# Counting all edges in the first 28 items of layer 0 of a relational graph network, and three smaller moves

## The edit

- The 64 stages of the count: before, two in each of the first 17 gathered items and one in each of the next 30. After, three in each of the first 8 and two in each of the next 20, and the last 19 have none. Six stage buffers are held in place of four; they share memory with the last layer's weights, which are loaded once layer 0's gathers have arrived.
- In layer 0 the two "tile" items stand behind the first gathered item (tile 2, the largest) in place of ahead of it.
- In layers 0 and 1, the next layer's products of the next-to-last item stand in the middle of the last item's quads ("end"), in place of behind its sum.
- Of the first layer's products, ten tiles in place of eight stand ahead of the x windows (`XHOSTS` says which tiles each part of a window hosts; 39 in all, before 41).
- The splits of an item's quads (`cut`) take numbers that are no power of two.

```diff
-STAGES_HELD = 4
+STAGES_HELD = 6
+STAGES_OF = 8 * (3,) + 20 * (2,)
-XPARTS = (8, 4, 4) + 12 * (2,) + (1,)
+XHOSTS = ((2, 2, 2, 2), (2, 2), (2, 1)) + 11 * ((2,),) + 2 * ((1,),)
+XPARTS = tuple(len(hosts) for hosts in XHOSTS)
...
-    EARLY = 10
+    EARLY = 12
...
-    FIRST_X = T - sum(XPARTS)
+    FIRST_X = T - sum(sum(hosts) for hosts in XHOSTS)
...
         if l == 0:
-            for j in range(KT):
-                made.append(("tile", j, j, j + 1))
-            made += [run for run in (("build", 2, KT, KT + MANY), ("build", 1, KT + MANY, BUILT),
-                                     ("plain", None, BUILT, T)) if run[2] < run[3]]
+            made.append(("build", stage_run(0), 0, 1))
+            made += [("tile", j, 1 + j, 2 + j) for j in range(KT)]
+            n, s = 1, 1 + KT
+            for many, items in itertools.groupby(STAGES_OF[1:]):
+                here = len(list(items))
+                made.append(("build", stage_run(n), s, s + here))
+                n, s = n + here, s + here
+            made += [("plain", None, s, T - 1), ("plain", "end", T - 1, T)]
...
-        w_sb = sb("w_sb", [P, L, KD, RD])
+        w_sb = sb("w_sb", [P, L - 1, KD, RD])
...
-        dense = sb("dense", [P, max(STAGES_HELD * T * SEGS, BLOCK * (GROUP * R + D))])
-        stage = dense[:, 0:STAGES_HELD * T * SEGS].rearrange("p (w t s) -> p w t s", t=T, s=SEGS)
+        shared = sb("shared", [P, KD * RD + max(STAGES_HELD * T * SEGS - KD * RD, BLOCK * (GROUP * R + D))])
+        stage = shared[:, 0:STAGES_HELD * T * SEGS].rearrange("p (w t s) -> p w t s", t=T, s=SEGS)
+        last_w = shared[:, 0:KD * RD].rearrange("p (k n) -> p k n", n=RD)
+        dense = shared[:, KD * RD:]
...
-            return eng.snap(((first * (parts - i) + end * i) >> parts.bit_length()) << 1)
+            whole = 1 << (parts - 1).bit_length()
+            share = round(whole * i / parts)
+            return eng.snap(((first * (whole - share) + end * share) >> whole.bit_length()) << 1)
...
+            after_first = sp.snap(x_total + total)
+            tell_arrived(0, after_first)
+            sp.wait_ge(flushed, 16 * STAGES_OF.count(3) * 3)
+            load_weights(L - 1, last_in)
+            tell_arrived(after_first, sp.snap(x_total + total * L))
...
+                elif g == "end":
+                    def amid():
+                        empty_root((l + 1) * T + T - 2)
+                        empty_products((l + 1) * T + T - 2)
+
+                    one_hots(l, t, before, after_first, amid=amid)
...
             x_tile(8, 0)
             products(7, 1, 0)
+            x_tile(9, 1)
+            products(8, 0, 0)
+            x_tile(10, 0)
+            products(9, 1, 0)
             pe.wait_ge(plan_in, 48)
...
+                elif g == "end" and inner:
+                    add_steps(*steps_here, [None, lambda: products((l + 1) * T + T - 2, 0, l + 1)])
...
             for l in range(L):
                 walk(pe, l, item, close_group)
                 if l < L - 1:
-                    products((l + 1) * T + T - 2, 0, l + 1)
                     transpose_h(l, T - 1)
                     products((l + 1) * T + T - 1, 0, l + 1)
```

More of the change, by code:

```diff
@@ L95, in relational_graph_layers, with stage_run @@
     FAR_T = BLOCK - NEAR
-    MANY = max(0, UNITS // BATCH - (T - KT))
-    BUILT = KT + UNITS // BATCH - MANY
+    BUILDS = len(STAGES_OF)
     ROW_X = T + 1
     PLANS = T + 1 + XWINDOWS + 1
-    FIRST_X = T - sum(XPARTS)
-    TWICE = sum(len(share) for share in SHARES if 2 in share)
+    FIRST_X = T - sum(sum(hosts) for hosts in XHOSTS)
+    def stage_run(n):
+        return STAGES_OF[n], sum(STAGES_OF[:n]) - STAGES_OF[n] * n
     def runs(l):
@@ L123, in runs @@
                 s += 1
-        if s < T:
-            made.append(("plain", None, s, T))
+        made += [("plain", None, s, T - 1), ("plain", "end", T - 1, T)]
         return made
@@ L225, in relational_graph_layers @@
         o_sb = sb("o_sb", [P, D])
-        late = w_sb[:, 1:L, :, :].rearrange("p l k n -> p (l k n)")
+        late = w_sb[:, 1, :, :].rearrange("p k n -> p (k n)")
         rows_f = late[:, 0:CP]
         dst_f = late[:, CP:2 * CP]
-        dst_v = late[:, 2 * CP:3 * CP]
+        dst_v = shared[:, 0:CP]
         spread_hi = dst_v
@@ L233, in relational_graph_layers @@
         reach = dst_f
-        spread = late[:, 3 * CP:4 * CP]
+        spread = shared[:, CP:2 * CP]
         chunk_no = gath_flat[:, 0:CP]
@@ L286, in relational_graph_layers @@
         late_in = sem("late_in")
+        last_in = sem("last_in")
         dve_step = sem("dve_step")
@@ L347, in relational_graph_layers, with w_of @@
         block = ctx.enter_context(nc.Block())
+        def w_of(l, k, a, b):
+            return w_sb[:, l, k, a:b] if l < L - 1 else last_w[:, k, a:b]
         def edge_view(a):
@@ L392, in units_before, with held @@
             return eng.value_load(bplan[0:1, ds(u * BPLAN + 1, 1)], min_val=0, max_val=UNITS * CP)
+        def held(eng, t, of, k):
+            apart = max(of[0], 2)
+            at = (t - KT) % 2 * apart + k if isinstance(t, int) else eng.snap(((t - KT) & 1) * apart + k)
+            return stage[:, ds(at, 1), :, :]
         def column(c, n=1):
@@ L415, in closes, with first_stage @@
             return kind == "dense" and of[1] + of[2] * (s1 - s0) == BLOCKS
-        def stages_before(s):
-            n = min(s, BUILT) - KT
-            return max(0, 2 * n if n <= MANY else n + MANY)
+        def first_stage(t, of):
+            return of[0] * (t - KT) + of[1]
         def walk(eng, l, item, done=None):
@@ L459, in load_x @@
                 sp.dma_start(xin[:, i, :], x[ds((t + i) * P, P), :]).then_inc(x_in[i], 16)
-            with sp.Fori(2, EARLY, 2) as t:
+            with sp.Fori(2, EARLY - 2, 2) as t:
                 for i in range(2):
@@ L469, in _ @@
             sp.dma_start(bplan[0:1, :].rearrange("a (u k) -> a u k", k=BPLAN), bplan_c[0:UNITS, :]).then_inc(plan_in, 16)
+            load_x(EARLY - 2, 0)
+            load_x(EARLY - 2, 1)
             load_x(EARLY, 0)
@@ L472, in _, with load_weights, tell_arrived @@
                 sp.dma_start(root_sb[:, l, :, :], roots[l].rearrange("(k p) e -> p k e", p=P)).then_inc(late_in, 16)
-            for l in range(1, L):
+            def load_weights(l, loaded):
                 for k in range(KD):
-                    sp.dma_start(w_sb[:, l, k, :].rearrange("p (r e) -> p r e", e=D),
-                                 weights[l, :, k * P:(k + 1) * P, :].rearrange("r k e -> k r e")).then_inc(late_in, 16)
+                    sp.dma_start(w_of(l, k, 0, RD).rearrange("p (r e) -> p r e", e=D),
+                                 weights[l, :, k * P:(k + 1) * P, :].rearrange("r k e -> k r e")).then_inc(loaded, 16)
+            for l in range(1, L - 1):
+                load_weights(l, late_in)
             sp.wait_ge(plan_in, 48)
             x_total, _, total, _ = totals(sp)
[L480 to L485, removed]
+            def tell_arrived(first, end):
+                with sp.Fori(first, end, PAIRS) as s:
+                    landed = sp.snap(s * (16 // PAIRS) + 16)
+                    for i in range(SLOTS):
+                        sp.wait_ge(gathered[i], landed)
+                        if i % 2:
+                            sp.sem_inc(arrived, 1)
+            after_first = sp.snap(x_total + total)
[3 more added lines that the diff above has]
+            tell_arrived(after_first, sp.snap(x_total + total * L))
         @block.gpsimd
@@ L577, in _ @@
                                        xrow_t[:, column((chunk + (g - first)) * 2, 4)]).then_inc(rows_ready, 1)
[L578 to L585, removed]
+                    for _ in range(XHOSTS[w][i]):
+                        if n + 1 < T:
+                            h_t_copy(n + 1, (n + 1) % 2)
+                        if n + 3 < T:
+                            rows = min(P, N - (n + 3) * P)
+                            act.dma_start(xin[0:rows, (n + 3) % 2, :],
+                                          x[(n + 3) * P:(n + 3) * P + rows, :]).then_inc(x_in[(n + 3) % 2], 16)
+                        y_take(n, n % 2)
+                        n += 1
             def name_rows(l, t, after_one, ahead=1, after=(None,)):
@@ L636, in load_block, with flush @@
                     "(t p) d -> p t d", p=P)).then_inc(block_in[part], 16)
-            def flush(s, many):
-                w = stages_before(s) if many is None else many * (s - KT) + (2 - many) * MANY
-                stages = many or (2 if s - KT < MANY else 1)
+            def flush(t, of):
+                w = first_stage(t, of)
                 if not isinstance(w, int) or w > 0:
                     act.wait_ge(flushed, w * 16)
-                act.wait_ge(count_taken, (w + stages) * BATCH + 1)
-                for k in range(stages):
-                    held = (w + k) % STAGES_HELD if isinstance(w, int) else act.snap((w + k) & (STAGES_HELD - 1))
+                act.wait_ge(count_taken, (w + of[0]) * BATCH + 1)
```

(55 more changed lines are left out.)

11 lines of the change are left out of this document (5 added, 6 removed).

## The computation

```python
seg = edge_type * N_NODES + dst
def _rgcn_layer(x, W, root, bias, src, dst, seg):
    agg = jax.ops.segment_sum(x[src], seg, num_segments=N_REL * N_NODES)
    agg = agg.reshape(N_REL, N_NODES, -1)
    return jnp.einsum('rnd,rde->ne', agg, W) + x @ root + bias
h = x
for l in range(N_LAYERS - 1):
    h = jax.nn.relu(_rgcn_layer(h, weights[l], roots[l], biases[l], src, dst, seg))
h = jax.nn.sigmoid(_rgcn_layer(h, weights[-1], roots[-1], biases[-1], src, dst, seg))
x = _layernorm(x + h, axis=-1)
```

## Where the time went without the edit

| what | value |
|---|---|
| time, median of 3 (lowest, highest) | 5609.27 us (5604.5, 5611.79) |
| the profiled execution: its time, its span | 5606.81 us, 5604.7 us |
| TensorE busy, mean granted clock | 4754.2 us (85%), 0.937 of full |
| GpSimd busy (its gathers) | 3928.3 us (70%) |
| gathers from ytab: number, busy, idle before them | 3744, 3616.6 us, 1284.9 us, of it 1103.7 "issue" |
| chain that ended last, by engine | PE 39%, POOL 31%, issue 16%, DMA 5% |
| count matmuls L1304 | 884 (two a visit), 228.9 us busy |
| stretch 1300 to 1700 us (layer 0): POOL, PE busy | 303.91, 340.64 of 400 us |
| stretch 2160 to 2280 us (late layer 0): POOL, PE busy | 86.54, 108.86 of 120 us |

### One profiled run, no edit

How to read it: one execution, slowest core, us unless ns; L and a number is a source line. 1 busy time by engine, 2 the same in 40 slices (tenths; PEclk the granted TensorE clock), 3 DMA queues, 4 the chain that set the end, 5 groups by cost and what they waited for, 6 DMA issues and landing times.

```text
span 5604.7 us, 93329 instructions
## 1 busy us (share of the span) xinstructions
PE 4754.2 (85%) x15886; PEld 2896.5 (52%) x15887; DVE 2158.0 (39%) x4917; ACT 506.4 (9%) x1506; POOL 3928.3 (70%) x4072
## 2 busy tenths in 40 slices
PE   7999888888898899778999999888778988876665
PEld 4555545444555555445555555555445555554443
DVE  5111255556555555422233334344322222333333
ACT  2222200000000000000000000000000111111111
POOL 1654477777777777477777766777677777777776
PEclk9999988999999999999999999999998999997778
DMA  5555434555555656556866775555566766654443
GB/s 186 175 167 168 143 107 146 169 168 184 174 195 183 198 187 195 180 174 184 237 203 206 222 222 155 155 165 170 159 193 180 210 182 185 202 159 117 121 121 105
DMA packets 619567, 974.28 MB, mean 174 GB/s; under 512 B 198081, under 2 KB 443469, under 8 KB 619469
## 3 DMA queue, kind: packets, MB, share of 16 engines
q0 software_dynamic: 195072, 532.94, 32.9%
q10 hardware_dynamic: 410612, 428.87, 23.1%
q1 hardware_dynamic: 13785, 11.32, 0.7%
HBM read 728.76 MB, written 244.03 MB: 174 GB/s over the span
## 4 chain that ended last, share of the span: by engine, by line
PE 39%; POOL 31%; issue 16%; DMA 5%; DVE 3%; DVEq 2%; ACTq 2%; ACT 1%; POOLq 1%; SPq 0%
POOL gath L507 31%; PE bank L1238 17%; PE bank L1172 11%; PE bank L1333 6%; DMA gath<-ytab,rowslot 3%; PE bank L1165 2%; PE bank L1304 1%; DMA gath<-in_x,rowslot 1%; PE bank L1352 1%; ACTq L357 1%; DVE hot L911 1%; DVE ystage L995 1%; DVEq L357 1%; DVEq L388 0%; PE bank L1151 0%
## 5 line engine op out<-in xcount | busy, mean ns | idle before, releaser
L507 POOL DMA_INDIRECT gath<-ytab,rowslot x3744 | 3616.6, 966 | 1284.9 <-issue 1103.7
L1238 PE MATMUL bank<-gath,hot 128*128 x9328 | 2521.8, 418 | 603.0 <-SPq L485 452.8
L1238 PEld LDWEIGHTS bank<-gath,hot 128*128 128x128 f32 x9328 | 1822.9, 205 | 1232.5 <-issue 994.6
L911 DVE SCALAR_TENSOR_TENSOR hot<-node_no,base,dst_t 128x256 f32<-128x256 f32 x2142 | 1018.6, 485 | 1871.9 <-PE bank L1238 1836.7
L1172 PE MATMUL bank<-w_sb,h_t 128*128 128x512 f32 x2352 | 1037.5, 594 | 0.0
L1333 PE MATMUL bank<-dense 128*128 128x512 f32 x1568 | 714.2, 608 | 47.0 <-DMA dense<-htab 30.6
L1172 PEld LDWEIGHTS bank<-w_sb,h_t 128*128 128x128 f32 x2352 | 449.4, 191 | 503.1 <-issue 489.0
L507 POOL DMA_INDIRECT gath<-in_x,rowslot x320 | 308.8, 965 | 367.5 <-ACT rowslot L576 279.6
L595 ACT COPY rowslot<-rows_t x936 | 180.8, 193 | 4086.1 <-PE bank L1238 3516.4
L1333 PEld LDWEIGHTS bank<-dense 128*128 128x128 f32 x1568 | 304.5, 196 | 398.2 <-issue 362.2
L973 DVE TENSOR_TENSOR s_sb<-bank,rin 128x256 f32<-128x256 f32 x147 | 62.4, 424 | 667.3 <-issue 324.9
(11 more groups left out here) (198 smaller groups left out, 860.1 us busy)
## 6 DMA issues: line engine op xcount, KB each, us to landing
ytab<-ystage ACTq DMA_DIRECT2D x294, 512.0 KB
gath<-ytab,rowslot POOLq DMA_INDIRECT x3744, 2.8
dense<-atab ACTq DMA_DIRECT2D x56, 1024.0 KB
atab<-dense ACTq DMA_DIRECT2D x64, 784.0 KB
dense<-atab ACTq DMA_DIRECT2D x56, 768.0 KB
dense<-htab ACTq DMA_DIRECT2D x56, 512.0 KB
dense<-htab ACTq DMA_DIRECT2D x56, 384.0 KB
rtab<-rstage ACTq DMA_DIRECT2D x147, 128.0 KB
```

The source lines that it names most:

```text
L507: pool.indirect_dma_start(out=gath[:, i, :], out_offset=None, in_=table, in_offset=bass.IndirectOffsetOnAxis(ap=rowslot[:, i:i + 1], axis= ...
L911: V.scalar_tensor_tensor(hot[:, 2 * j:2 * j + 2, :], node_no[:, :].unsqueeze(1).broadcast_to([P, 2, P]), base[:, ds(row, 1)], given[:, col ...
L1238: made = mm(acc[:, 0:D], lhsT=hot[:, i, :], rhs=gath_flat[:, ds(of[i], D)], start=False, stop=False)
```

## Forecast, written ahead of the run

GpSimd, at its saturated rate, was taken to bound most of layer 0, so what counts is where gathers stop. Terms: -16 - 6 - 9 + 8 + 2 = -21 us, so 5588 us, 8 times in 10 within 5562 and 5610.

## On the chip

Run time went up by 0.62%.

The changed kernel takes 5645.2 us (median of 4 runs, 5641.13 to 5647.68), the kernel before beside it 5610.53 us (5604.5 to 5615.59): a ratio of 1.0062, 95% interval 1.0044 to 1.0079. It is about 35 us slower.

A forecast was written before the change was run, and what follows sets the result against it.

The forecast's parts named there:

- The end of layer 0: From layer 0's last gather to layer 1's first: without late units and count stores, the gap becomes layer 1's, -16 us.
- the late tiles: In 2160 to 2280 us of layer 0, gathers lose some 6 us to a busy TensorE; this comes back, -6 us.
- Ahead of the x windows: Before layer 0's gathers: two more product tiles fill TensorE's idling for the plan and for the first rows, -9 us.
- The next-to-last products inside the last item: Ends of layers 0 and 1: moved into the last sum, but TensorE hardly idles there and h's latency is bare, about 0.
- Tiles 19 to 29: Layer 0, tiles 19 to 29: the added stages put TensorE near GpSimd's pace, +2 us.
- The start of layer 0: Tiles 2 and 3: old stops of 10.6 and 9.4 us go, ScalarE's wait for two sums stops 28 us, net +8.
- the way to the other side: Slower case, 5625 us: TensorE and VectorE behind through eight items, start stops 45 us, weights' load delays stores; slower 0.11.

## Afterwards

### Why the prediction was wrong

It forecast 5588 us, 21 us faster; the kernel became about 35 us slower, 5645.2 us. The main cause is the packing of the counts into layer 0's first 28 gathered items: it holds the gathers up for 50.6 us in about the first eight items (three stages each, together with the new place of the tile items) and for 30.9 us in tiles 19 to 29 (two stages in place of one), and these are visits' time. With stages spread again and the tile items ahead again, the kernel took 5584.44 us; with the tile items ahead and the stages packed, 5643.64 us. Between these two the packing alone takes the first 400 gathers from 526.3 to 573.4 us and tiles 19 to 29 from 320.7 to 351.9 us. With one visit a unit in place of all, and everything else of the change kept, the kernel took 5550.45 us (one run, whose counts are incomplete).

Step by step:

- **The end of layer 0, -16 us for the gap and -6 for the late tiles: right in size, in part by luck.** I argued that with no units in the last 19 items and no count stores the gap between the last gather and layer 1's first is that of layer 1. The stop fell from 47.72 to 30.75 us, -17.0. But in the three kernels that had units in all items but the last two it was 39.0 to 41.1 us: 7 to 9 of the 17 us come without emptying the late items. In the one of 5584.44 us rows were named 15.3 us behind the last sum, as after the full change, in place of 27.0 before it; the next-to-last products (7.03 us) no longer stand there, nor do the count stores (4.58 us of ScalarE's queue). No run tells these two apart. The late tiles' gathers, forecast -6, gained 9.2 us, and in those three kernels 1.8 us at most, so that gain is the emptied items'.
- **Ahead of the x windows, -9 us: right in kind, too small by 16 us.** The first gather of layer 0 came 25.4 us earlier (682.4 to 657.0), and 21.7 and 23.5 us earlier in the two kernels with the tile items ahead again. I had priced two waits of TensorE; it was busy in more of its idle time than these: 263.88 in place of 252.96 us of the first 300, and 245.90 in place of 240.97 of the next 260.
- **The next-to-last products inside the last item, 0 at both ends: not 0 at either end, as far as it shows.** At the end of layer 0 the move may have a part in the 11.7 us gained behind the last sum; no run shows how large. At the end of layer 1, where nothing else was changed, the stop grew from 29.57 to 34.09 us, and in the six other kernels that had this part it was 30.7 to 34.0. The sum closes 16.1 us behind the last gather's end in place of 6.5 (+9.6), and from the sum to the first gather it takes 18.0 in place of 23.0 us (-5.1).
- **Tiles 19 to 29, +2 us: the first step that failed.** I wrote that the added stages put TensorE "near GpSimd's pace there"; they put it behind that pace. Measured: +30.9 us. A unit costs more than its matmuls: there is idling between visits, and around each unit waits for VectorE's one-hots and copies, which VectorE makes in turn with those of the sums. In 1700 to 1740 us VectorE's busy time rose from 21.57 to 28.24, TensorE's fell from 35.91 to 33.63, and that of GpSimd from 30.24 to 25.11. With only the first eight items packed the same stretch took 311.6 us, and with one visit a unit 310.0: the cost is the visits'.
- **The start of layer 0, +8 us: the step that failed most.** The +8 was a new stop of 28 us, for ScalarE's wait for two sums before it names tile 3's rows, less the two stops of 20 us in sum that stood there before the change, which were to go. The sum held no term for the three stages an item in tiles 3 to 9; they stood only in the way to the other side. Measured: +50.6 us to the 401st gather. Those old stops did not go: the gathers still stopped for 11.11 and 6.47 us in tile 2's item, ahead of the new stop of 38.20 us. And to price the new stop by the wait that ends it was a mistake, as two limits lie one behind the other. The names: with six quads named ahead, the single stop became three with 33.9 us in sum and the kernel stayed at 5642.98 us. And the work: with the tile items ahead again the stop went and the kernel stayed at 5643.64 us, the gathers now stopping for a full ring at many places (67.1 us in stops over 1 us, against 69.3). TensorE's waits for the visits' one-hots grew from 24.3 to 43.4 us in 660 to 1240 us (10.8 of it for the very first), and those for gathered rows fell from 17.1 to 4.9 us. Only with the stages spread did the order matter: 5618.73 us with the tile items second, 5584.44 us with them first, 34 us and not 8. In the kernel of 5618.73 us the stop before tile 3 was 23.63 and 5.20 us, so the 28 us were about right for a kernel whose stages aren't packed, but 14.76 us of stop stayed ahead of it. The packing's own cost, 47 us up to the 401st gather, I had taken for nothing.
- **The way to the other side that I named, 5625 us, happened in its first half:** TensorE and VectorE did stay behind the gathers through the first eight items, and the start stopped for 56 us (11.11, 6.47 and 38.20), where I had named 45. With 11 in 100 for slower I gave it far too little, and tiles 19 to 29 were missing from it. Its second half, a delay by the load of the last weights, did not show.

Two smaller things hid in that start. The tile items ahead had covered VectorE's making of the keys: TensorE now idles 10.79 us for its first visit, at 679 us. (In the kernel of 5584.44 us the keys were made while TensorE did the first tile item's matmuls.) And where the program has VectorE load registers for an item's units, before it does anything else for the item, the profile shows 7.19 us without work with six units (for tile 2), 6.48 us with four (at 1722), 4.96 us with two (before, at 1698). Neither is the main cause: with one visit a unit both are still there (10.64 us and the same loads), and the stops are gone but for 20 us.

The Trainium skill, Perfetto Trace Analysis, section Optimization Strategy, says that a kernel whose most-contended engine changes over time may gain when its regimes are interleaved. These runs bear it out from the other side: the spread counts were such an interleaving, and to gather them cost 59 us in the order of before.

The granted clock is not the main cause, though it was low in tile 2's item: 0.63 of full in 680 to 720 us, where TensorE had idled 10.79 us and then did visits. In the kernel of 5584.44 us it was 0.70 in the same 40 us, and the kernel with one visit a unit, at 5550.45 us the shortest, had the lowest mean of all (0.925, against 0.935 after the full change). In tile 2's second unit a pair of count matmuls took 0.50 us at times and 0.83 us at others while the spacing of the visits was 1.1 us in both, so the clock did not set it. What the lower clock cost the other matmuls of that item stays open. That the clock has just two levels, 1.2 and 2.4 GHz, is told by the Trainium skill, TensorE: Matmul & The Clock Gate, section "What's actually happening"; a mean of 0.63 is then a stretch mostly at the lower one.

What stays open: how the visits' time divides between VectorE's one-hots and TensorE's own loop. No run made the one-hots cheaper and left the matmuls alone. In tile 2's item one-hots came every 0.93 us and visits every 0.99 to 1.1 us, so both engines' loops are near the same pace, and making one of them cheaper may gain little.

### What to carry to other kernels

Where a saturated engine (here GpSimd, 1.25 us a gather) is fed back by another through a ring of fixed depth, work moved from its late items into its early ones isn't free because the average has slack: slack can't be saved beyond the ring, so each item has to fit by itself, and what it needs is the time from one closed sum to the next, waits for the helper engine included, not busy time. Before a stop is priced by the wait that ends it, ask what the next limit behind it would allow: if that is as late, removing the wait gains nothing, and two parts of a change that each cost time (here 59 and 34 us alone) may cost hardly more together (61 us) than the larger of them. Count time at milestones of the saturated engine (its n-th gather) in both traces; it splits a difference of 35 us into terms of +51, +31, -25, -17 and -9 that the totals hide.

### What the runs showed of the hardware

The short loop of visits, with a semaphore in each, took longer on TensorE than its matmuls: in one unit the two matmuls of a visit came every 1.1 us, at 0.50 and at 0.83 us a pair alike, and in another, at 0.83 us a pair, every 0.99 us; VectorE's two one-hots, 0.25 and 0.48 us, came every 0.93 us. Ahead of an item with six units, where its program loads registers, VectorE did no work for 7.19 us, against 4.96 us for two. Two loads of the last layer's weights (2 MB) between the gathers of layers 0 and 1 did not show: rows were named 4.1 us after the last copy of products ended there (2375.59 to 2379.73), and as much before the change at the end of layer 1, where there was no such load (3991.86 to 3996.01).
